# Softmax denominators from a column of ones, and q/k rows spread channel by channel

## The edit

Two things change. The loads of q and k write rows g, g+6, g+12, ... (row = 6 x channel + group) where they wrote rows 16g to 16g+15; q and k are permuted alike. And the value weights are centred over a head's 32 channels once, in the token stage; the last channel of each head then has weights 0 and bias 1, so that its output is the sum of the exponentials. After the mixing, the last channel is set to minus the sum of the other 31.

```diff
-            sp.dma_start((qe, ke)[side][16 * g:16 * g + 16, :, :].rearrange("d (c m) n -> d c (m n)", c=2),
+            sp.dma_start((qe, ke)[side][g:96:6, :, :].rearrange("d (c m) n -> d c (m n)", c=2),
                          scratch[part, side].rearrange("c (d m) n -> d c (m n)", m=8)).then_inc(done, 16)
...
+                def centred_values():
+                    values = W("avg", 0, INNER, rows=65).rearrange("p (h d) -> p h d", d=DV)
+                    v.wait_ge(s["w_rest"], 16)
+                    v.tensor_reduce(vsum[:, :], values, AX_X, ALU.add).then_inc(s["e_vsum"], 1)
+                    v.wait_ge(s["e_vsum"], 1)
+                    v.tensor_scalar(vneg[:, :], vsum[:, :], -1 / DV, None, ALU.mult).then_inc(s["e_vneg"], 1)
+                    v.wait_ge(s["e_vneg"], 1)
+                    v.tensor_tensor(values, values, vneg[:, :].unsqueeze(2).broadcast_to([65, HEADS, DV]), ALU.add).then_inc(s["e_vcent"], 1)
+                    v.wait_ge(s["e_vcent"], 1)
+                    v.memset(values[0:64, :, DV - 1], 0.0)
+                    v.memset(values[64:65, :, DV - 1], 1.0).then_inc(s["e_vw"], 1)
...
+                            if pair == 3:
+                                centred_values()
...
-        def centre(eng, m, k, part=ALL):
+        def squares(eng, m, k, part=ALL):
-            eng.tensor_tensor(oc[:, at, :], O[k][:, t0:t1].rearrange(...), each(no[:, at], ...), ALU.add).then_inc(s["oc"], 1)
-            eng.tensor_tensor(o2[:, at, :], oc[:, at, :], oc[:, at, :], ALU.mult).then_inc(s["o2"], 1)
+            eng.tensor_tensor(o2[:, at, :], heads_of(k, t0, t1), heads_of(k, t0, t1), ALU.mult).then_inc(s["o2"], 1)
...
-                        a = act.activation(E[u % 3][:, m, :], s_ps[u % 2][:, m, 0:L], ACT.Exp, bias=nmx[:, u % 4, m:m + 1],
-                                           accum_out=Z[k][:, u, m:m + 1])
+                        a = act.activation(E[u % 3][:, m, :], s_ps[u % 2][:, m, 0:L], ACT.Exp, bias=nmx[:, u % 4, m:m + 1])
...
-                    v.tensor_reduce(so[:, at], O[k][:, t0:t1]..., AX_X, ALU.add).then_inc(s["so"], 1)
-                    v.tensor_scalar(no[:, at], so[:, at], -1 / DV, None, ALU.mult).then_inc(s["no"], 1)
+                    v.tensor_reduce(values[:, :, DV - 1], values[:, :, 0:DV - 1], AX_X, ALU.add, negate=True).then_inc(s["c31"], 1)
...
                 def mix(m, k, c, part):
                     if part == 0:
-                        v.wait_ge(s["ex"], U * m + 4 * c + 6)
-                        v.reciprocal(rz[:, :, :], Z[k][:, 4 * c:4 * c + 4, :]).then_inc(s["rz"], 1)
+                        v.wait_ge(s["ot_ps"], N + 3)
+                        v.reciprocal(rz[:, :, :], maps[:, :, :, DV - 1]).then_inc(s["rz"], 1)
                     if part == 1:
-                        v.tensor_tensor(rzl[:, :, :], rz[:, :, :], lamv..., ALU.mult).then_inc(s["rzl"], 1)
+                        v.tensor_tensor(mixed[:, :, :, :], maps, rz[:, :, :].unsqueeze(3)..., ALU.mult).then_inc(s["otm"], 1)
                     if part == 2:
-                        v.tensor_tensor(mixed[:, :, :, :], misc..., rzl..., ALU.mult).then_inc(s["otm"], 1)
-                    if part == 3:
-                        v.tensor_tensor(O[k]..., mixed[:, 0], mixed[:, 1], ALU.add).then_inc(s["ot"], 1)
+                        v.scalar_tensor_tensor(O[k]..., mixed[:, 1], lamv[:, 1:2], mixed[:, 0], ALU.mult, ALU.add).then_inc(s["ot"], 1)
...
-                        mixing(old, 2)
+                        mixing(old, 0)
+                        mixing(old, 1)
...
                             maxima(b, w)
-                        mixing(now, 0)
-                        mixing(old, 3)
+                        mixing(old, 2)
...
                             second_map(b, w)
-                        mixing(now, 1)
```

More of the change, by code:

```diff
@@ L175, in tok_stage @@
         po = sb("po", [128, 4, 64])
+        vsum, vneg = sb("vsum", [65, HEADS]), sb("vneg", [65, HEADS])
         ahead_ps, misc = ps("ahead", [128, 512]), ps("misc", [128, 512])
@@ L184, in tok_stage @@
             ex z rz rzx p1 p2 v_ps vs b_ps b_used agg agb o_ps po o_done
-            fold e_pad e_one e_sm e_nm e_hc e_hs e_ssq e_ve e_rs e_hn e_ps e_ht e_hi e_rest e_mid e_lo e_val e_q0_dram e_q1_dram e_q2_dram e_k0_dram e_k1_dram e_k2_dram e_qe""")
+            fold e_vsum e_vneg e_vcent e_vw e_pad e_one e_sm e_nm e_hc e_hs e_ssq e_ve e_rs e_hn e_ps e_ht e_hi e_rest e_mid e_lo e_val e_q0_dram e_q1_dram e_q2_dram e_k0_dram e_k1_dram e_k2_dram e_qe""")
         FRONT = [("ht", 0)] + [("qk", c) for c in range(4)] + [("vg", c) for c in range(NT)]
@@ L350, in attention_front @@
                             pe.wait_ge(s["e_rest"], c)
+                        else:
+                            pe.wait_ge(s["e_vw"], 1)
                         mm = pe.matmul(bank[:, :], hT[:, 128 * c:128 * c + 128], W("avg"), start=True, stop=True)
@@ L738, in attention_stage @@
         E = [sb(f"e{k}", [128, 2, L]) for k in range(3)]
-        Z = [sb(f"z{k}", [128, U, 2]) for k in range(2)]
-        rz, rzl = sb("rz", [128, 4, 2]), sb("rzl", [128, 4, 2])
+        rz = sb("rz", [128, 2, 4])
         DT = [sb(f"dt{k}", [128, 2, 4, NT, 128]) for k in range(2)]
@@ L744, in attention_stage @@
         O = [sb(f"o{k}", [128, NT, HEADS, DV]) for k in range(2)]
-        so, no, vo, ro = (sb(n, [128, 24]) for n in ("so", "no", "vo", "ro"))
+        so, vo, ro = (sb(n, [128, 24]) for n in ("so", "vo", "ro"))
         oc, o2, sg, of = (sb(n, [128, 24, DV]) for n in ("oc", "o2", "sg", "of"))
@@ L754, in attention_stage @@
             sm nm hc hs ssq ve rs hn ht_ps ht qk_ps hi rest mid lo q_dram k_dram qe vg_ps val
-            s_ps mx ex t0_ps t1_ps dt0 dt1 av_ps av ot_ps rz rzl otm ot
-            so no oc o2 sso vo ro on og ob sg of ft_ps ft op_ps hp h
+            s_ps mx ex t0_ps t1_ps dt0 dt1 av_ps av ot_ps rz otm ot
+            c31 o2 sso vo ro on og ob sg of ft_ps ft op_ps hp h
             r_zeros r_ones r_ps r_hT t_used f_ps f_used """ + norm_names("r0") + " " + gate_names("r0"))
@@ L800, in attention_stage, with heads_of, gated @@
         ALL, EARLY, LATE = (0, NT, 0), (0, NT - 1, 0), (NT - 1, NT, 1)
-        def centre(eng, m, k, part=ALL):
+        def heads_of(k, t0, t1):
+            return O[k][:, t0:t1].rearrange("p a b c -> p (a b) c")
+        def squares(eng, m, k, part=ALL):
             t0, t1, order = part
             at = slice(HEADS * t0, HEADS * t1)
[L805 to L808, removed]
-            eng.tensor_tensor(o2[:, at, :], oc[:, at, :], oc[:, at, :], ALU.mult).then_inc(s["o2"], 1)
-        def gated(eng, m, part=ALL):
+            eng.wait_ge(s["c31"], m + order + 1)
+            eng.tensor_tensor(o2[:, at, :], heads_of(k, t0, t1), heads_of(k, t0, t1), ALU.mult).then_inc(s["o2"], 1)
+        def gated(eng, m, k, part=ALL):
             t0, t1, order = part
@@ L814, in gated @@
             eng.wait_ge(s["ro"], m + order + 1)
-            eng.tensor_tensor(o2[:, at, :], oc[:, at, :], each(ro[:, at], rows, DV), ALU.mult).then_inc(s["on"], 1)
+            eng.tensor_tensor(o2[:, at, :], heads_of(k, t0, t1), each(ro[:, at], rows, DV), ALU.mult).then_inc(s["on"], 1)
             eng.wait_ge(s["on"], m + order + 1)
@@ L895, in body @@
                     if not first:
-                        centre(pl, n - 1, 1 - k)
+                        squares(pl, n - 1, 1 - k)
                         deviations(n - 1)
-                        gated(pl, n - 1)
+                        gated(pl, n - 1, 1 - k)
                 def epilogue():
                     gate_plus_one(B - 1, 1)
-                    centre(pl, B - 1, 1, EARLY)
+                    squares(pl, B - 1, 1, EARLY)
                     deviations(B - 1, EARLY)
@@ L1203, in heads_a @@
                     v.wait_ge(s["ot"], G * m + 2 * t1 + 1)
-                    at = slice(HEADS * t0, HEADS * t1)
-                    v.tensor_reduce(so[:, at], O[k][:, t0:t1].rearrange("p a b c -> p (a b) c"), AX_X, ALU.add).then_inc(s["so"], 1)
-                    v.wait_ge(s["so"], m + order + 1)
-                    v.tensor_scalar(no[:, at], so[:, at], -1 / DV, None, ALU.mult).then_inc(s["no"], 1)
+                    values = heads_of(k, t0, t1)
+                    v.tensor_reduce(values[:, :, DV - 1], values[:, :, 0:DV - 1], AX_X, ALU.add, negate=True).then_inc(s["c31"], 1)
                 def heads_b(m, part=ALL):
@@ L1218, in mix @@
                     N = G * m + c
+                    maps = misc[:, 0:256].rearrange("p (m h c) -> p m h c", m=2, h=4)
                     if part == 0:
-                        v.wait_ge(s["ex"], U * m + 4 * c + 6)
-                        v.reciprocal(rz[:, :, :], Z[k][:, 4 * c:4 * c + 4, :]).then_inc(s["rz"], 1)
+                        v.wait_ge(s["ot_ps"], N + 3)
+                        v.reciprocal(rz[:, :, :], maps[:, :, :, DV - 1]).then_inc(s["rz"], 1)
                     if part == 1:
@@ L1224, in mix @@
                         v.wait_ge(s["ot"], N + 1)
```

(20 more changed lines are left out.)

## The computation

```python
def _L0_attn_ref(x, Wq, Wkv, Wout, bout, Wg, bg, ...):   # x: 32 images x 384 tokens x 64
    q, (k, v) = x @ Wq, split(x @ Wkv)                   # 16 maps of q and k (16 wide), 8 heads of v (32 wide)
    attn = softmax(einsum('bhid,bhjd->bhij', q * scale, k))
    attn = attn.reshape(b, H, 2, n, n)
    attn = attn[:, :, 0] - lam * attn[:, :, 1]
    out = einsum('bhij,bhjd->bhid', attn, v)
    mu, var = mean(out, -1), var(out, -1)                # over the 32 of a head
    out = (out - mu) * rsqrt(var + 1e-5) * ln_gamma + ln_beta
    out = out * (1 - LAMBDA_INIT) * sigmoid(x @ Wg + bg)
    return out @ Wout + bout
```

## Baseline

| | |
|---|---|
| median of 3 runs | 455.32 us |
| profiled execution | 455.68 us, span 453.9 us |
| cores | 449.4 to 453.9 us, granted clock 0.903 to 0.922 |
| busy share PE / VectorE / ScalarE / GpSimd | 81% / 69% / 57% / 29% |
| DMA, packets of the main queue | 28.83 MB; highest rate of a slice 338 GB/s |
| token stage, attention, rest | to about 106 us, to about 300 us, to the end |
| issue to landing of a 192 KB load of q or k (first image and every second one) | 5.4 us (q), 7.9 us (k), median |

### One profiled run, no edit

How to read it: one execution, slowest core, us unless ns; L and a number is a source line. 1 busy time by engine, 2 the same in 40 slices (tenths; PEclk the granted TensorE clock), 3 DMA queues, 4 the chain that set the end, 5 groups by cost and what they waited for, 6 DMA issues and landing times. The chain is left out here.

```text
span 453.9 us, 8233 instructions; the slowest of 8 cores (449.4 to 453.9 us)
## 1 busy us (share of the span) xinstructions
PE 369.1 (81%) x2968; PEld 197.3 (43%) x2968; DVE 313.7 (69%) x654; ACT 258.9 (57%) x686; POOL 131.0 (29%) x97
## 2 busy tenths in 40 slices
PE   2777988713999989999899997989757979889995
PEld 1112133101666656666566665657233333233332
DVE  1745977824787889988898888997963651656232
ACT  2352215503799968988789986886612363337341
POOL 1294361700330024670456501391521000110000
PEclk9969569955799989999999998999957899899998
DMA  8982101980059201970049300000000005000700
GB/s 183 338 322 78 57 1 35 141 138 1 20 112 157 28 2 55 161 102 2 9 102 161 46 1 1 2 2 1 1 0 0 2 1 130 12 0 4 156 1 18
DMA packets 12972, 29.35 MB, mean 65 GB/s; under 512 B 3556, under 2 KB 9732, under 8 KB 12420
## 3 DMA queue, kind: packets, MB, share of 16 engines
q1 hardware_dynamic: 12932, 28.83, 29.9%
HBM read 23.66 MB, written 5.16 MB: 64 GB/s over the span
## 5 line engine op out<-in xcount | busy, mean ns | idle before, releaser
L1073 ACT ACTIVATE a_e<-a_s,a_nmx 128x384 f32<-128x384 f32 x192 | 111.1, 593 | 15.4 <-DVE a_nmx L1170 15.2
L1170 DVE TENSOR_REDUCE a_nmx<-a_s 128x2 f32<-128x768 f32 x96 | 91.2, 951 | 10.5 <-PE a_s L914 10.1
L924 PE MATMUL a_t<-w,a_e 128*128 128x128 f32 x576 | 86.9, 283 | 8.6 <-DVE a_dt L1198 7.0
L924 PEld LDWEIGHTS a_t<-w,a_e 128*128 128x128 f32 x576 | 68.9, 145 | 29.2 <-DVE a_dt L1198 11.4
L1198 DVE COPY a_dt<-a_t 128x384 f32<-128x384 f32 x96 | 51.8, 540 | 0.5 <-PE a_t L924 0.3
L1081 ACT COPY a_dt<-a_t 128x384 f32<-128x384 f32 x96 | 47.5, 495 | 7.2 <-PE a_t L924 7.0
L1815 ACT ACTIVATE k_gl<-k_l 128x768 f32<-128x768 f32 x36 | 29.0, 811 | 30.5 <-PE k_l L1739 30.5
L1073 ACT ACTIVATION_READ_ACCUMULATOR a_e<-a_s,a_nmx 128x1 f32 x192 | 41.2, 215 | 0.0
L914 PE MATMUL a_s<-n_ke,n_qe 96*128 96x384 bf16 x96 | 25.6, 352 | 17.8 <-SPq L838 12.9
L1739 PE MATMUL k_l<-k_hTr,w 64*128 64x384 f32 x144 | 33.2, 540 | 2.5 <-ACT k_gl L1815 1.5
L1748 PE MATMUL k_a<-k_gl,w 128*64 128x384 f32 x144 | 31.4, 520 | 0.0
(11 more groups left out here) (373 smaller groups left out, 646.5 us busy)
## 6 DMA issues: line engine op xcount, KB each, us to landing
w<-pack_dram SPq DMA_DIRECT2D x1, 3478.0 KB, 29.1
n_scratch<-n_parts SPq DMA_DIRECT2D x12, 288.0 KB, 2.8
k_wb<-k_gates SPq DMA_DIRECT2D x8, 384.0 KB, 6.7
n_qe<-n_scratch SPq DMA_DIRECT2D x12, 192.0 KB, 5.4
n_ke<-n_scratch SPq DMA_DIRECT2D x12, 192.0 KB, 7.9
a_qe<-n_scratch SPq DMA_DIRECT2D x12, 192.0 KB, 6.6
a_ke<-n_scratch SPq DMA_DIRECT2D x12, 192.0 KB, 8.4
x_r<-x_dram SPq DMA_DIRECT2D x4, 512.0 KB, 10.1
```

The lines of the kernel that those rows point to most:

```text
L924: mm = pe.transpose(t_ps[m][:, 128 * j:128 * j + 128], E[u % 3][:, m, 128 * j:128 * j + 128], W("ident"))
L1073: a = act.activation(E[u % 3][:, m, :], s_ps[u % 2][:, m, 0:L], ACT.Exp, bias=nmx[:, u % 4, m:m + 1], accum_out=Z[k][:, u, m:m + 1])
L1170: v.tensor_reduce(nmx[:, u % 4, :], s_ps[u % 2][:, :, 0:L], AX_X, ALU.max, negate=True).then_inc(s["mx"], 1)
```

## A guess before measuring

The prediction took q and k spreading to bound the hand-over and three nearly full engines the attention loop. It summed 4 + 8 + 1 - 1.5 = 11.5 us to 444 us, range 437 to 450 us.

## Timing with the edit

New time over old: 0.9744, so faster.

The changed kernel takes 443.64 us (median of 4 runs, 443.18 to 444.47) against 455.27 us for the kernel before: a ratio of 0.9744, 95% interval 0.9726 to 0.9761, or 11.6 us less. The profiled execution took 443.41 us, with a span of 441.6 us on core 3 and a granted clock of 0.916 to 0.935 over the cores.

What follows compares the result with a forecast made beforehand.

Steps and rivals of the forecast that it cites:

- the hand-over: Token stage to attention: loads writing every sixth row flow faster than those crowding 16 neighbouring partitions; 4 us less.
- the two sources of the gain: Faster q and k loads at the start of attention, 4 us, and less ScalarE and VectorE work in its loop, 8 us.
- the loop: Attention loop, about 190 us: accumulator reads and a VectorE multiplication go, not all returns; 8 us less.
- The set-up: Token stage: five small added VectorE instructions centre the value weights, about 1.5 us more.
- the stores are as before: Spreading of q and k before attention: only the twelve 192 KB loads get faster, the stores do not change.
- at most 7 us: Start of attention: upper limit of the gain, as compute itself ends at about 95 us; 4 us counted.
- what was counted: Attention loop, ScalarE: accumulator reads of 214 ns, half overlapped, about 0.1 us x 192 = 19 us go.
- PE at 93% busy: Attention loop: PE stays at 93%, one reason why not all the removed work returns; 8 us counted.
- The multiplication by lambda: Attention loop, VectorE: the multiplication that goes took 332 ns x 24 = 8 us.
- taken as paid: Attention loop: reciprocal ahead of the maxima, some 0.2 us in 24 places, counted within the loop's 8 us.
- The rival of a slower kernel: Loads limited otherwise, accumulator reads hidden, 24 maxima delayed 0.25 us each, 6 us plus 1.5 us setup: 462 us; slower 0.05.
- The shorter normalisation: End of the attention stage: a shorter normalisation saves 1 us.

Runs made afterwards that it cites:

- The column of ones alone: The changed kernel with the q and k loads writing 16 neighbouring rows again; 451.61 us, ratio 0.9909.

## Afterwards

### Why the prediction was right in its sum and wrong in several of its terms

The main cause of the 11.6 us is the row order of the q and k loads: with that change alone the kernel took 447.9 us against 455.6 us, 7.7 us less, all of it in the hand-over from the token stage to attention. The column of ones alone took 451.6 us, 4.0 us less. The prediction of 444 us was met at 443.6 us with the direction and the two sources of the gain right, but the hand-over was put too low and the loop too high, and these two nearly cancel, which is luck. The set-up cost some 2 us where 1.5 were forecast.

**The hand-over: 4 us forecast, 7.7 us measured.** It was read rightly that almost no compute engine worked from 94 to 102 us while DMA engines that were 0.96 busy moved only 130 GB/s, and that the destination rows were the reason. With 16 neighbouring rows a load, the queue moved 121 GB/s at a share of 0.99 from 82 to 88 us; with every sixth row 251 GB/s at 0.91, and the median load of 192 KB landed in 3.7 to 4.1 us where it took 5.4 to 8.4. The packets and bytes are the same; only the partitions written differ. The Trainium skill (SBUF — State Buffer, "Door 1: The DMA port swizzle") says that a DMA's rate goes by how many of 16 ports its partitions reach, with four neighbouring partitions on one port, and has 104 GB/s measured for partitions 0 to 15. The trace agrees in direction, with 251 against 121 GB/s; no run here shows the ports themselves.

The step that failed was "the stores are as before". q and k are stored and read back in three parts one after the other, and a part's stores stood in the same queue behind the slow loads of the part before. From the last store of the second part to the loads that wait for it, 7.1 us went by in the kernel before and 2.0 us with the new rows alone; in the third part 5.3 and 1.3 us; the median store landed in 6.7 us before and in 2.7 us then. The bound of "at most 7 us" was rough too: it ran from the last compute to the last DMA, to the nearest microsecond, and the gain came to 7.7 us. After the change the token stage's last VectorE instruction ends at 96.6 us and attention's first scores come at 100.9 us on core 3, and of this the DMA engines are idle from 98 us on. What is left lies between two stages with neither compute nor, for its larger part, DMA at work; that still faster loads would gain little follows from this but was not tried.

**The loop: 8 us forecast, 4.8 to 5.1 us measured.** ScalarE did lose about what was counted: its busy time over the whole kernel fell from 258.9 to 242.4 us, 16.5 us. But putting the sums back into the changed kernel cost just 2.9 us (446.5 against 443.6), so at most about a sixth of that time was on the path. Much of the rest shows as waits: those of the exponentials for the maxima rose from 11.6 to 15.0 us, and those of ScalarE's copies for the transpositions from 4.7 to 8.7 us. That PE at 93% busy would be what keeps the rest, as the prediction had it, is wrong. With 21 us of PE's value products left out, the loop shortened by 4.4 us in the changed kernel and 4.3 us in the one before, and the lead of the change did not grow; the gain came in the first and the last of the four images, and none in the two middle ones (102.1 us together with and without these products). What fits is that the round of scores, maxima, exponentials and transpositions, between engines that each keep a written order, paces the loop; that VectorE alone does, 146 of 160 us busy in the kernel with less PE work, was not ruled out. The prediction also took the loop to be 190 us long; from the first scores to the last transposition of a map it was 208 us.

VectorE's part was mis-sized as well. The multiplication by lambda was counted at its mean, 332 ns x 24 = 8 us, and nothing was set against it. But the mixing addition, which now multiplies too, became longer: 442 ns in the mean against 335 ns. By the means a mixing went from 193 + 332 + 425 + 335 = 1285 ns to 204 + 425 + 442 = 1071 ns, or 5 us less over 24 mixings, and VectorE's busy time in the whole kernel fell by the same 5 us (313.7 to 308.7 us). The multiplication's median was 158 ns, its mean is made by a few long ones (one of 1.8 us), and by the medians the 24 mixings gained only 2 us. What of this was on the path no run shows: the loop's gain beyond that of the accumulator reads is 4.8 - 2.7 = 2.1 us.

**The reciprocal ahead of the maxima: taken as paid, which was not tested alone.** The rival of a slower kernel rested on it delaying 24 maxima. Moved behind them together with the product, it made the kernel 7.7 us slower (451.4 us). The product frees the PSUM bank for which PE waits in order, and PE stood up to 3.1 us before its next task; about half of what the two middle images lost (1.9 of 3.4 us each) fell in the two units at the place of the longest of these waits. For the pair the place ahead of the maxima is the better one. The reciprocal's own cost there stays open: VectorE waited 6.8 us for the transposed outputs from 130 to 300 us, against 4.1 us before.

**End of the stage and set-up.** The shorter normalisation gave 1.6 us (1 forecast). Centring the weights once, ahead of attention, cost 1.7 to 2.1 us (1.5 forecast); its five instructions sum to 0.40 + 0.17 + 0.42 + 2 x 0.065 = 1.1 us, and the rest was not traced.

### What to carry to other kernels

A DMA queue that is busy and slow at once is a finding: compare GB/s at equal busy share between stretches, and let each transfer write partitions that lie far apart when it writes only a few. Count what stands behind a slow transfer in its queue, not the transfer alone. Of work taken off one engine in a loop that passes through three nearly full engines, only a fraction comes back (here a sixth of ScalarE's 16.5 us and a fifth of PE's 21 us, and almost nothing of either in the images where the engines carry the neighbouring images' work too), so price it by putting it back or doubling it rather than by its busy time; and before moving an instruction "out of the way" of the next one, look at which buffer it frees.

### What was not expected of the hardware

- A ScalarE exponential of 128x384 that also sums shows a read of 214 ns behind it, but starts of successive exponentials were only about 0.1 us further apart: two with sums took 1.11 us from the first's start to the next copy's (223.05 to 224.16 us in the kernel before), two without 0.94 us (281.26 to 282.20 us in the changed kernel).
- A VectorE multiplication of 128x8 took 0.16 us mostly and 0.62 us when it started at 236.01 us, while GpSimd was in a subtraction from 235.69 us that took 0.92 us; both ended at 236.6 us. Only this one of the long ones was followed up. The Trainium skill (SBUF — State Buffer, "SBUF: two separate sides") says that a GpSimd instruction that reads SBUF and a VectorE instruction with two SBUF inputs share a pair of ports, which whichever starts first holds for its whole length. This instance in the trace agrees. A mean over such a group is then no price for one instruction.
- The row order of a load's destination changed nothing in the number of packets and bytes, and took its median landing time from 5.4 to 3.7 us for q and from 7.9 to 3.7 us for k, with 251 GB/s at a busy share of 0.91 against 121 GB/s at 0.99.
